# The last attention tile of a fused two-layer network: order of its reciprocals, PSUM banks of its products, place of a padding memset

**Trace summary.** How to read it: one execution, slowest core, us unless ns; L and a number is a source line. 1 busy time by engine, 2 the same in 40 slices (tenths; PEclk the granted TensorE clock), 3 DMA queues, 4 the chain that set the end, 5 groups by cost and what they waited for, 6 DMA issues and landing times.

```text
span 551.6 us, 9982 instructions
## 1 busy us (share of the span) xinstructions
PE 506.1 (92%) x3285; PEld 416.1 (75%) x3286; DVE 356.6 (65%) x875; ACT 281.0 (51%) x531; POOL 184.3 (33%) x236
## 2 busy tenths in 40 slices
PE   3997989999989998989999999677999999999994
PEld 1556978887968876767777787566888888888883
DVE  5875879547457335566677685456777777777761
ACT  2587554215123265556555564026666666666651
POOL 3026629984032032332213210210433333333332
PEclk9998999999999999899999999899999999999999
DMA  8999001000010059100000003861122222222211
GB/s 332 399 340 290 1 20 58 1 0 1 2 38 1 0 227 413 39 31 21 11 24 10 30 21 141 341 223 33 25 36 37 38 38 38 38 38 38 29 15 24
DMA packets 25813, 47.47 MB, mean 86 GB/s; under 512 B 2224, under 2 KB 21168, under 8 KB 25392
## 3 DMA queue, kind: packets, MB, share of 16 engines
q1 hardware_dynamic: 21408, 41.76, 21.3%
q0 software_dynamic: 4080, 5.15, 6.5%
q10 hardware_dynamic: 288, 0.08, 0.1%
HBM read 32.01 MB, written 14.98 MB: 85 GB/s over the span
## 4 chain that ended last, share of the span: by engine, by line
PE 75%; DVE 9%; ACT 6%; issue 5%; POOL 3%; DMA 1%; POOLq 0%; SPq 0%; ACTq 0%; DVEq 0%
PE ps L1768 16%; PE ps L1788 11%; PE ps L1561 6%; PE ps L1659 5%; PE ps L1644 4%; PE ps L1456 4%; PE ps L1674 4%; PE ps L1617 4%; PE ps L1583 4%; PE ps L1776 3%; PE ps L1693 2%; PE ps L1621 2%; PE ps L1543 1%; ACT work L782 1%; DVE nmax L1213 1%
## 5 line engine op out<-in xcount | busy, mean ns | idle before, releaser
L1768 PE MATMUL ps<-split,xsT 128*128 128x512 f32 (+1 forms) x414 | 93.8, 379 | 1.1 <-DVE split L1363 1.0
L1768 PEld LDWEIGHTS ps<-split,xsT 128*128 128x128 f32 x414 | 74.7, 188 | 13.5 <-issue 1.2
L1363 DVE TENSOR_TENSOR split<-early,split 128x1408 fp32r<-128x1408 f32 x46 | 72.8, 1623 | 6.6 <-ACT split L848 6.2
L1788 PE MATMUL ps<-mid,work 128*128 x276 | 63.4, 379 | 0.8 <-ACT work L837 0.8
L848 ACT CAST split<-early 128x1408 fp32r x46 | 62.6, 1365 | 0.9 <-issue 0.9
L615 POOL TENSOR_TENSOR rstd<-mhalf 128x1 f32<-128x1 f32 x23 | 21.7, 942 | 118.9 <-ACT work L844 118.9
L1213 DVE TENSOR_REDUCE nmax<-ps 128x1 f32<-128x128 f32 (+7 forms) x64 | 45.4, 752 | 22.4 <-PE ps L1644 22.2
L1788 PEld LDWEIGHTS ps<-mid,work 128*128 128x128 f32 x276 | 52.0, 190 | 7.0 <-issue 1.0
L1345 DVE TENSOR_TENSOR work<-work,ps 128x704 f32<-128x704 f32 x23 | 20.4, 888 | 42.4 <-PE ps L1768 42.4
L833 ACT ACTIVATE work<-ps 128x704 f32<-128x704 f32 x22 | 16.8, 762 | 48.4 <-PE ps L1768 48.4
L782 ACT ACTIVATE work<-ps,nmax 128x128 f32<-128x128 f32 (+7 forms) x48 | 35.9, 751 | 2.9 <-DVE nmax L1213 2.9
(11 more groups left out here) (260 smaller groups left out, 1140.4 us busy)
## 6 DMA issues: line engine op xcount, KB each, us to landing
early<-m_w SPq DMA_DIRECT2D x16, 704.0 KB, 9.3
expert_in<-pad SPq DMA_DIRECT2D x8, 1040.0 KB, 12.5
mid<-m_w SPq DMA_DIRECT2D x8, 640.0 KB, 9.0
work<-expert_in SPq DMA_DIRECT2D x23, 130.0 KB, 2.9
early<-factors SPq DMA_DIRECT2D x1, 2048.0 KB, 11.1
early<-wq SPq DMA_DIRECT2D x1, 2048.0 KB, 15.4
mid<-f_w SPq DMA_DIRECT2D x1, 2048.0 KB, 19.7
rows<-x_in SPq DMA_DIRECT2D x4, 256.0 KB, 3.6
```

The lines of the kernel that those rows point to most:

```text
L1363: V.tensor_tensor(lo, expert_w(e, w), hi.bitcast(F32), ALU.subtract).then_inc(s_wlo[w], 1)
L1768: last = mm(up_flat[:, c0:c1], xsT[px][b][:, k, :], split_w[pw][:, k, c0:c1], start=(k == 0 and px == pw), stop=(k == KD - 1 and px == 1))
L1788: last = mm(ps[:, 6, 0:D], eaT[:, b, c, :], we[:, c, :], start=(c == 0), stop=(c == IB - 1))
```

**Timings so far.**

| what | value |
|---|---|
| median of 3 runs | 554.32 us (553.63 to 555.8) |
| span of the profiled execution | 551.6 us |
| mean granted TensorE clock in it | 0.989 of full speed |
| TensorE busy | 506.1 us, 92% |
| VectorE busy | 356.6 us, 65% |
| ScalarE busy | 281.0 us, 51% |
| GpSimd busy | 184.3 us, 33% |
| last value products of attention start (L1674) | 347.67 us |
| last scatter of a tile's rows starts (L592) | 366.13 us |
| first transposes of an expert tile (L1756) | 371.79 us |

**Computes.**

```python
x = x + _L0_attn_ref(_layernorm(x), ...)      # a state-space mixer with a gated feed-forward part
x = x + _L0_ffn_ref(_layernorm(x), ...)       # a mixing matrix
x = x + _L1_attn_ref(_layernorm(x), ...)      # attention, 8 heads of 64 (queries summed over 4 groups)
x = x + _L1_ffn_ref(_layernorm(x), ...)       # 8 experts, 2 chosen for each token
...
scores = jnp.einsum('bqgnh,bknh->bnqk', gq, k) / jnp.sqrt(jnp.float32(d_head))
pattern = jax.nn.softmax(jnp.where(causal, IGNORE, scores), axis=-1)
z = jnp.einsum('bknh,bnqk->bqnh', v, pattern)
attn_out = jnp.einsum('bqnh,nhd->bqd', z, W_O)
...
probs = jax.nn.softmax(x @ gate_w.T, axis=-1)
topk_vals, topk_idx = jax.lax.top_k(probs, TOP_K)
topk_vals = topk_vals / jnp.sum(topk_vals, axis=-1, keepdims=True)
y = jnp.einsum('tei,ehi->teh', silu(g) * u, w2)      # g, u: rows through the expert's w1, w3
out = jnp.einsum('te,teh->th', combine, y)
```

**Change tried.** The last tile (index TT - 1) gets PSUM banks of its own: 0 for the transposed reciprocals, 1 for the value products of its last pair, 2 for the output product. On TensorE its reciprocals are transposed, and its last value products made, ahead of tile TT - 2's counts; its normalisation is cut into the first three pairs and the last. Eight filler matmuls ahead of the last output product are dropped, two other groups of fillers write bank 3. On GpSimd the last tile's rstd comes ahead of tile TT - 2's scatters, and the memset of the padding comes behind the last scatters.

```diff
@@ -340,6 +340,15 @@
             m, h = divmod(u, 2)
             return 2 * h if m // PAIRS >= GT else 2 * (m % 2) + h
 
+        def inv_bank(i):
+            return 6 + (i + 1) % 2 if i < TT - 1 else 0
+
+        def out_bank(i):
+            return 6 + i % 2 if i < TT - 1 else 2
+
+        def attended_bank(m):
+            return 6 + (m // PAIRS) % 2 if m < STEPS - 1 else 1
+
         def score_row(u):
             at = score_banks(u)
             return ps[:, at:at + 2, :].rearrange("p a b -> p (a b)")[:, 0:(u // HEADS + 1) * P]
@@ -420,7 +429,7 @@
             below_v = 2 * QB * T // (IB * D)
             for e in range(below_v):
                 sp.dma_start(ew2[:, e, 0:(IB - 1) * D], m_w2[:, e]).then_inc(s_e2, 16)
-            sp.wait_ge(s_zT, TT)
+            sp.wait_ge(s_zT, TT + 1)
             for e in range(early_w3, below_k):
                 sp.dma_start(ew3[:, e], m_w3[:, e]).then_inc(s_e13, 16)
             sp.wait_ge(s_pv, TT * HEADS // 2)
@@ -571,6 +580,12 @@
                 nc.gpsimd.tensor_tensor(q_lo[:, pair, :], q, q_hi[:, pair, :].bitcast(F32),
                                         ALU.subtract).then_inc(s_qs, 1)
 
+            def route_rstd(t):
+                pool.wait_ge(s_var, GROUPS * PH_MOE + t + 1)
+                nc.gpsimd.tensor_tensor(rstd[:, t:t + 1], veps[:, t:t + 1], mhalf[:, t:t + 1],
+                                        ALU.pow).then_inc(s_rstd, 1)
+                pool.wait_ge(s_rstd, GROUPS * PH_MOE + t + 1)
+
             pool.wait_ge(s_padded, (E + 1) * 16)
             pool.wait_ge(s_rstd, GROUPS * PH_MOE)
             pool.wait_ge(s_qa, scalar_fills(QB - 1))
@@ -581,10 +596,8 @@
                 if i + 1 < TT:
                     for pair in range(2):
                         split_queries((i + 1) * HEADS // 2 + pair)
-                if i == TT + 1:
-                    pool.wait_ge(s_pv, TT * HEADS // 2)
-                    nc.gpsimd.memset(mid[ILAST:P, :].rearrange("p (e r) -> p e r", e=E)[:, :, (IB - 1) * D:],
-                                     0.0).then_inc(s_w2pad, 1)
+                if i == TT:
+                    route_rstd(TT - 1)
                 if i >= 2:
                     t = i - 2
                     pool.wait_ge(s_slots, t + 1)
@@ -592,12 +605,12 @@
                         nc.gpsimd.indirect_dma_start(
                             out=slots_in, out_offset=bass.IndirectOffsetOnAxis(ap=slot_i[:, t, k:k + 1], axis=0),
                             in_=slot_rows[:, t, :], in_offset=None).then_inc(s_scat, 16)
-                if 1 <= i <= TT:
-                    t = i - 1
-                    pool.wait_ge(s_var, GROUPS * PH_MOE + t + 1)
-                    nc.gpsimd.tensor_tensor(rstd[:, t:t + 1], veps[:, t:t + 1], mhalf[:, t:t + 1],
-                                            ALU.pow).then_inc(s_rstd, 1)
-                    pool.wait_ge(s_rstd, GROUPS * PH_MOE + t + 1)
+                if 1 <= i < TT:
+                    route_rstd(i - 1)
+                if i == TT + 1:
+                    pool.wait_ge(s_pv, TT * HEADS // 2)
+                    nc.gpsimd.memset(mid[ILAST:P, :].rearrange("p (e r) -> p e r", e=E)[:, :, (IB - 1) * D:],
+                                     0.0).then_inc(s_w2pad, 1)
                 if i + 1 < TT:
                     if i >= 2:
                         pool.wait_ge(s_scat, (i - 1) * TOP * 16)
@@ -793,7 +806,7 @@
                 act.wait_ge(s_inv_tr, i + 1)
                 if i >= 1:
                     act.wait_ge(s_zT, i)
-                nc.scalar.copy(inv_rows, ps[:, 6 + (i + 1) % 2, :]).then_inc(s_inv, 1)
+                nc.scalar.copy(inv_rows, ps[:, inv_bank(i), :]).then_inc(s_inv, 1)
 
             def routed_feature_major(i):
                 act.wait_ge(s_rT, i + 1)
@@ -814,8 +827,10 @@
                     logits_exp(i - 2)
                 if 1 <= m <= STEPS:
                     probs_feature_major(2 * m - 2)
-                if rel == 2 and 1 <= i <= TT:
+                if rel == 2 and 1 <= i < TT:
                     reciprocal_rows(i - 1)
+                if m == STEPS + 1:
+                    reciprocal_rows(TT - 1)
                 if rel == 0 and i >= 2:
                     routed_feature_major(i - 2)
                 if wide and m <= STEPS:
@@ -1235,9 +1250,17 @@
                 V.tensor_tensor(zT.rearrange("p a b -> p (a b)"), ps[:, 6 + i % 2, :], inv_rows,
                                 ALU.mult).then_inc(s_zT, 1)
 
+            def last_normalised():
+                dve.wait_ge(s_inv, TT)
+                dve.wait_ge(s_ao, TT - 1)
+                for c, m in ((slice(0, (QB - 1) * P), STEPS - 2), (slice((QB - 1) * P, QB * P), STEPS - 1)):
+                    dve.wait_ge(s_pv, m + 1)
+                    V.tensor_tensor(zT.rearrange("p a b -> p (a b)")[:, c], ps[:, attended_bank(m), c],
+                                    inv_rows[:, c], ALU.mult).then_inc(s_zT, 1)
+
             def add_attention(i):
                 dve.wait_ge(s_ao, i + 1)
-                V.tensor_tensor(x[:, i, :], x[:, i, :], ps[:, 6 + i % 2, 0:D], ALU.add).then_inc(s_x3, 1)
+                V.tensor_tensor(x[:, i, :], x[:, i, :], ps[:, out_bank(i), 0:D], ALU.add).then_inc(s_x3, 1)
 
 
             iota_e = iota[:, 0:E].unsqueeze(1).broadcast_to([P, TOP, E])
@@ -1309,8 +1332,10 @@
                     probs_feature_major(2 * m - 1)
                 if rel == 0 and 1 <= i <= TT:
                     reciprocals(i - 1)
-                if rel == 2 and 1 <= i <= TT:
+                if rel == 2 and 1 <= i < TT:
                     attended_normalised(i - 1)
+                if m == STEPS + 1:
+                    last_normalised()
                 if rel == 3 and 1 <= i <= TT:
                     add_attention(i - 1)
                     route_variance(i - 1)
@@ -1671,32 +1696,34 @@
                 for j in range(i + 1):
                     for h in range(2):
                         n = 2 * pair + h
-                        last = mm(ps[h * DH:(h + 1) * DH, 6 + i % 2, pair * P:(pair + 1) * P],
+                        last = mm(ps[h * DH:(h + 1) * DH, attended_bank(m), pair * P:(pair + 1) * P],
                                   v_sb[:, j, n * DH:(n + 1) * DH], pT[(2 * m + h) % 4][:, j * P:(j + 1) * P],
                                   start=(j == 0), stop=(j == i))
                 last.then_inc(s_pv, 1)
 
             def reciprocals_transposed(i):
                 pe.wait_ge(s_pinv, i + 1)
-                if i >= 1:
+                if i == TT - 1:
+                    pe.wait_ge(s_pr, TT * HEADS)
+                elif i >= 1:
                     pe.wait_ge(s_cnt_read, i)
                 for pair in range(PAIRS):
-                    last = nc.tensor.transpose(ps[:, 6 + (i + 1) % 2, pair * P:(pair + 1) * P],
+                    last = nc.tensor.transpose(ps[:, inv_bank(i), pair * P:(pair + 1) * P],
                                                inv_cols[:, pair * P:(pair + 1) * P], ident)
                 last.then_inc(s_inv_tr, 1)
 
             def attention_out(i):
-                if i == TT - 1:
-                    keep_busy(8, 0)
                 pe.wait_ge(s_zT, i + 1)
                 for c in range(QB):
-                    last = mm(ps[:, 6 + i % 2, 0:D], zT[:, c, :], wo_sb[:, c, :], start=(c == 0), stop=(c == QB - 1))
+                    if i == TT - 1 and c == QB - 1:
+                        pe.wait_ge(s_zT, TT + 1)
+                    last = mm(ps[:, out_bank(i), 0:D], zT[:, c, :], wo_sb[:, c, :], start=(c == 0), stop=(c == QB - 1))
                 last.then_inc(s_ao, 1)
 
             pe.wait_ge(s_wo, 16)
             def route_transposed(i):
                 if i == TT - 1:
-                    keep_busy(16, 0)
+                    keep_busy(16, 3)
                 pe.wait_ge(s_hh, TT * PH_MOE + i + 1)
                 for k in range(KD):
                     last = nc.tensor.transpose(ps[:, 6 + i % 2, k * P:(k + 1) * P], hh[:, i, k * P:(k + 1) * P], ident)
@@ -1712,7 +1739,7 @@
             def route_counts(i):
 
                 if i == TT - 1:
-                    keep_busy(14, 0)
+                    keep_busy(14, 3)
                 pe.wait_ge(s_chosen, i + 1)
                 mm(ps[:, 6 + i % 2, D + E:D + 2 * E], lt_m, chosen[:, i, :], start=True, stop=True)
                 mm(ps[:, 6 + i % 2, D + 2 * E:D + 3 * E], ones, chosen[:, i, :], start=True, stop=True).then_inc(s_cnt, 1)
@@ -1727,10 +1754,13 @@
                     pe.wait_ge(s_qd, vector_fills(FILLS - 1))
                 if 1 <= m < PAIRS + 2:
                     keep_busy(3, 7)
-                if rel == 2 and 1 <= i <= TT:
+                if rel == 2 and 1 <= i < TT:
                     reciprocals_transposed(i - 1)
                 if rel == 3 and 1 <= i <= TT:
                     attention_out(i - 1)
+                if m == STEPS + 1:
+                    reciprocals_transposed(TT - 1)
+                    attended(STEPS - 1)
                 if rel == 0 and i >= 2:
```

(2 more changed lines are left out.)

**Forecast.** At the seam between attention and experts, a chain of short dependent last-tile steps was taken as the bound, not one engine. 4.9 + 1.5 less about 0.9 gave 5.5 us gained: 548.8 us, range 547.0 to 551.3.

**Outcome.** About level: a run takes 0.39% less time than it did.

| | before | after |
|---|---|---|
| median of 20 runs each, in turn on the same chip | 553.07 us (550.43 to 556.26) | 551.17 us (548.32 to 552.8) |
| ratio of the times | 1 | 0.9961, 95% interval 0.9942 to 0.998 |
| span of the profiled execution | 551.6 us | 549.6 us |
| mean granted TensorE clock in it | 0.989 | 0.983 |

A forecast was written before the change was run, and what follows sets the result against it.

The forecast's parts named there:

- The value products in TensorE's idle time: Seam, last tile: transposes and last value products during TensorE's 2.21 us routing wait; output product starts 4.9 us earlier.
- The memset's place: Padding memset no longer meets the last normalisation (1.97 us beside it, 0.40 without), so 1.5 us should go.
- ScalarE's wait for the last store: ScalarE's first expert weights wait for the last rows' store, queued behind weight loads; counted as 5 to 6 us gained there.
- the 0.9 us taken off the sum for store and memset: Deduction of about 0.9 us from 4.9 + 1.5, for the store's busy queue and the memset beside VectorE's table.
- only shift: Expert tiles behind the seam: said to be the same work, moved in time only; no separate term in the sum.
- Tile 6's scatters behind the last rstd: GpSimd's reordered scatters: claimed to cost nothing as long as they are out before tile 7's.
- TensorE's clock: Eight fillers gone, clock may fall around the seam; several slow stages would lose the gain and 2 us more: 556.5 us.
- The table beside the memset: The moved memset falls beside VectorE's table of expert tiles and may give back up to its 1.80 us.

**Why the prediction was right in its direction and wrong in its size.**

- **Main cause.** Forecast were 5.5 us, with a chance of 0.88 for more than 0.5%; measured were 0.39%, some 2 us, to which 0.10 had been given. The change does shorten the last tile's routing chain, by 7 us up to its slot numbers, but the kernel then waits for DMA transfers that the same change sends into a saturated queue. The last rows' store took 15.3 us to land instead of 10.3, tile 7's scatters 6.9 to 7.1 us instead of 2.5 to 3.1. With the last four expert weight loads moved out of that stretch in both kernels, the difference between them grew from 2 us to 5.7 (554.04 against 548.36 us). The changed kernel gained some 3.5 us from the move (its ratio to the kernel before went from 0.9961 to 0.9898), about what had been missing from 5.5, and the kernel before gained nothing (554.04 beside 553.36 us). A part of the 5.7 us is a loss of that edited kernel before, whose trace has slower fillers and up products at TensorE's lower clock.
- **The time lies in the stated range by luck.** 551.17 us is within 547.0 to 551.3, but the forecast counted from 554.32 us, and the kernel before took 553.07 beside the changed one. As a gain the range was 3.0 to 7.3 us, and 1.9 is not in it.
- **The value products in TensorE's idle time, forecast at 4.9 us: right, and a little more.** The last output product starts 5.5 us earlier, counted from tile 6's normalised rows, the last work ahead of it that is the same in both kernels; the value products ran in 1.97 us instead of 3.24, as assumed. TensorE no longer waited 2.21 us ahead of them: in three traces with that wait they took 2.73 to 3.37 us, in five without it 1.97.
- **The memset's place, forecast at 1.5 us: right for the instruction, worth nothing in the kernel.** The normalisation takes 0.41 us instead of 1.97. But with the memset alone put back, ahead of the last scatters, the time was 551.79 us (ratio to the kernel before 0.9965, beside 0.9961 with the whole change), although the slot numbers came 1.4 us later.
- **The step that failed: "5 to 6 us" for ScalarE's wait for the last store, and with it the 0.9 us taken off the sum for store and memset.** The prediction named this wait and the busy queue, and then priced the queue as if its drain moved with the release of the loads. ScalarE's start gained 1.4 us, and of the 7.1 us up to the slot numbers 2.5 were left at the first expert transposes. The bound stood in the DMA view of the kernel before: a gap of two 1.25 us slices at 47 and 99 GB/s between stretches at about 415, worth some 2 us. The earlier release filled this gap and did nothing else.
- **A second wait that the prediction let "only shift".** The expert tiles were taken as the same work, only shifted. But their slot tiles hang on the last scatters, which meet the same loads from GpSimd's queue. With the store alone put ahead of the loads, ScalarE was released at 361.29 us instead of 365.50, and the time was 549.14 us: the second expert tile's up products started 0.9 us earlier, not 3.9, as the scatters still took 6.1 to 6.5 us to land. The Trainium skill says in "DMA: Bandwidth & Descriptors", section "Queues, rings and completion order", that each DMA engine takes turns between the queues that have work for it, packet by packet. The trace agrees: tile 6's scatters, issued in the changed kernel at 351.21 and 352.58 us, behind the store (350.01), landed 6.1 to 6.3 us after their issue, amid the loads and ahead of the store (365.4); in the kernel before they took 3.2 to 3.6.
- **Tile 6's scatters behind the last rstd, forecast to cost nothing: right.** GpSimd had issued them by 353.54 us and then sat idle for 3.38 us until tile 7's slot numbers came.
- **TensorE's clock, given as the way to a slower kernel: it came, at a price of 1.2 us.** The clock was lower around the first expert tile (0.83 from 365 to 375 us, 1.00 before), and 18 up products took 5.65 us instead of 4.47. That is 1.2 us off the 2.5 us that the first slot tile had gained. (The 556.5 us given for this way stands 2.2 us above 554.32, not the 2 it names.) The eight dropped fillers did no harm where they had stood: from 339 to 357 us the clock was 0.91 before and 0.99 after. What lowered it later is not settled. In the kernel after, TensorE had been idle for 1.40 us ahead of the last 64 fillers, which then took 8.58 us (7.18 before), and for 2.76 us behind them; but with the four loads moved behind the third slot tile and no such pause behind the fillers, the second group of up products took 5.63 us all the same, in the kernel before (5.62) as in the changed one. With the memset alone put back, too, it was the second group that took 5.64 us, and the first took 4.41.
- **The table beside the memset, allowed up to 1.8 us: the full length in the trace, nothing in the time.** The table's step beside it took 1.79 us, and 0.18 with the memset elsewhere. It ended 4 us before the store landed. With the four loads moved behind the third slot tile, ScalarE was released by the table, and SyncE waited 0.7 us for it after the scatters had landed; but the first transposes came only behind TensorE's 64 fillers, at 365.35 us, when the slot tile had landed at 364.1, so that trace shows no cost either. No run took the memset away there.

One gap remains between the traces and the timed runs: from tile 6's row to the second up products the traces show 1.3 us, the timed runs about 2, with an interval of 1.1 to 3.2 us (0.20% to 0.58% of 553 us). The two agree within it; the 0.77 us by which the profiled execution was early at the seam lies in work that the change does not touch.

**What to carry to other kernels.**

When a change lets an engine finish sooner, list what its semaphores release, and read in the DMA view of the kernel before how much idle time the queue has there: here the early release won about that gap (2 us) and no more. A transfer that the next stage waits for, however small, should be issued ahead of bulk loads that nobody needs yet, and moving the loads can be worth more than the compute change was: here some 3.5 us on top of the change's 2, and nothing without the change. Two waits that end within a microsecond or two of each other hide one another: removing one (the store alone) shows little, so both have to be followed back to what they share.

**What the runs showed of the hardware.**

- A GpSimd memset of 1.80 us held a VectorE instruction for its whole length, in the place before and in the place after: 1.97 us instead of 0.40 for the normalisation, 1.79 instead of 0.18 for a table step of 24 columns. With the memset put back between the two, a routing step of 8 columns took 1.65 us instead of 0.23. The Trainium skill, "SBUF — State Buffer", section "SBUF: two separate sides", speaks of a port pair that GpSimd and, in some of its modes, VectorE lock for a whole instruction; the trace agrees in the length of the wait (1.79 beside 1.80 us).
- The last stretch of the loads ran at half rate: 206 and 210 GB/s in the two slices after 360 us, against 389 to 430 in those before. By the order of issue what was left in the queue was the load of the w2 tail, 512 KB into 64 of 128 partitions, and the store. The store is not the reason: with the store alone put ahead of the loads the last slices moved 211 and 215 GB/s, and with the loads moved behind the third slot tile, long after the store, 212 and 202. That the tail's 64 partitions are the reason was not tested by itself.
